# The late features' ids on ScalarE's queue, and another order of half tiles, products and z

**Trace summary.** One profiled execution on the slowest core, in us unless ns is written; L12 is line 12 of the kernel. 1 busy time (PEld: TensorE's weight loads), 2 busy tenths in 40 slices (PEclk: granted clock), 3 DMA queues, 4 the chain that ended last, 5 costly groups with the idle time before them and its releaser, 6 DMA issues.

```text
span 416.1 us, 8058 instructions
## 1 busy us (share of the span) xinstructions
PE 342.5 (82%) x3338; PEld 278.9 (67%) x3338; DVE 255.9 (62%) x208; ACT 202.3 (49%) x300; POOL 235.3 (57%) x255
## 2 busy tenths in 40 slices
PE   2999974098689988998989889989897198996877
PEld 1677863076579757865877579757884187984765
DVE  6899900297971896299817971899169395180100
ACT  5898742104355635652557355524582215553531
POOL 6777773047725777777647777777477600670000
PEclk9999997578899999999999999999999779998989
DMA  7857978539863895797748858877479542485230
GB/s 187 212 155 187 176 47 55 103 92 270 222 195 100 218 249 163 112 239 191 220 130 216 229 165 166 175 218 233 134 183 249 136 134 74 93 232 163 45 69 12
DMA packets 70455, 67.10 MB, mean 161 GB/s; under 512 B 42466, under 2 KB 57391, under 8 KB 70419
## 3 DMA queue, kind: packets, MB, share of 16 engines
q1 hardware_dynamic: 60723, 50.10, 46.1%
q0 software_dynamic: 7936, 16.27, 19.9%
q10 hardware_dynamic: 1760, 0.22, 0.3%
HBM read 48.47 MB, written 18.10 MB: 160 GB/s over the span
## 4 chain that ended last, share of the span: by engine, by line
PE 47%; DMA 17%; SPq 12%; DVE 10%; issue 9%; ACT 4%; ACTq 0%; DVEq 0%
PE emb_ps L688 11%; PE emb_ps L690 10%; PE gram_ps L718 9%; DVE onehot L861 8%; PE mlp_ps L735 7%; PE mlp_ps L744 6%; SPq L452 5%; DMA ids_b<-ids_onehot 5%; DMA products<-gram 4%; DMA moved<-halves 4%; DMA halves<-flips 3%; DMA h<-tbl_rows 2%; PE emb_ps L699 2%; SPq L489 2%; SPq L528 2%
## 5 line engine op out<-in xcount | busy, mean ns | idle before, releaser
L656 POOL DMA_INDIRECT rows<-tbl_rows,idx x248 | 234.5, 945 | 138.5 <-issue 72.2
L861 DVE TENSOR_TENSOR onehot<-ids_b,row_id 125x2048 fp32r<-125x2048 int32 x76 | 168.5, 2272 | 56.1 <-DMA ids_b<-ids_onehot 28.6
L688 PE MATMUL emb_ps<-onehot,table_hi 125*128 125x512 f32 (+1 forms) x416 | 159.2, 392 | 47.4 <-DVE onehot L861 40.3
L690 PE MATMUL emb_ps<-onehot,table_lo 125*128 125x512 f32 (+1 forms) x416 | 153.3, 378 | 0.0
L688 PEld LDWEIGHTS emb_ps<-onehot,table_hi 125*128 125x128 f32 x416 | 81.8, 197 | 78.3 <-issue 28.7
L690 PEld LDWEIGHTS emb_ps<-onehot,table_lo 125*128 125x128 f32 x416 | 81.8, 197 | 12.4
L718 PE MATMUL gram_ps<-emb 128*54 128x54 f32 x2048 | 59.3, 216 | 12.6 <-ACT gram L1046 8.4
L718 PEld LDWEIGHTS gram_ps<-emb 128*54 128x54 f32 x2048 | 55.3, 132 | 19.4 <-ACT gram L1046 9.4
L1027 ACT COPY emb<-moved 128x1024 f32<-128x1024 f32 (+1 forms) x21 | 42.3, 2015 | 47.9 <-DMA moved<-halves 47.6
L1046 ACT COPY gram<-gram_ps 118x432 f32<-118x432 f32 x64 | 32.6, 521 | 47.6 <-PE gram_ps L718 39.6
L995 ACT COPY held<-emb_ps 128x256 f32<-128x256 f32 x40 | 15.0, 375 | 71.7 <-PE emb_ps L690 71.6
(11 more groups left out here) (53 smaller groups left out, 132.6 us busy)
## 6 DMA issues: line engine op xcount, KB each, us to landing
halves<-flips SPq DMA_DIRECT2D x21, 512.0 KB
moved<-halves SPq DMA_DIRECT2D x84, 128.0 KB
ids_b<-ids_onehot SPq DMA_DIRECT2D x33, 256.0 KB, 5.7
products<-gram SPq DMA_DIRECT2D x28, 216.0 KB, 4.7
gram<-tbl_rows SPq DMA_DIRECT2D x9, 480.0 KB
rows<-tbl_rows,idx POOLq DMA_INDIRECT x248, 4.7
h<-tbl_rows SPq DMA_DIRECT2D x4, 480.0 KB
z<-products SPq DMA_DIRECT2D x14, 126.0 KB
```

Source lines behind the costliest of these rows:

```text
L656: pool.indirect_dma_start(out=rows[:, bank_number(p, t, n) % ROW_BANKS, f - first, :], out_offset=None, in_=gathered_tables[f], in_offset= ...
L688: nc.tensor.matmul(ps[:, 0:width], table_hi[0:ROWS, table, j, :], columns[:, c, :], start=j == 0, stop=False)
L690: last = nc.tensor.matmul(ps[:, 0:width], table_lo[0:ROWS, table, j, :], columns[:, c, :], start=False, stop=j == ROWS_PER - 1)
L861: nc.vector.tensor_tensor(onehot[0:ROWS, seq % ONEHOT_RING, 0:own * width].rearrange("p (j b) -> p j b", b=width), *operands, ALU.is_equal ...
```

**Old kernel.**

- timed runs, median of 3: 421.89 us (421.54 to 422.41)
- profiled execution: 417.94 us, its span 416.1 us
- PE busy: 342.5 us (82%)
- DVE busy: 255.9 us (62%)
- POOL busy: 235.3 us (57%)
- ACT busy: 202.3 us (49%)
- DMA, mean over the span: 161 GB/s

**Reference program.**

```
e = stack([tbl_f[ids[:, f]] for f in range(27)], axis=1)     # 2048 x 27 x 128
z = einsum('bnd,bmd->bnm', e, e)[:, i < j]                    # 2048 x 351
h = concatenate([z, dense_ctx], axis=1)                       # 2048 x 367
h = maximum(h @ W_top1 + b_top1, 0)                           # 512
h = maximum(h @ W_top2 + b_top2, 0)                           # 256
y = h @ W_top3                                                # 1
```

**Change tried.** Four things are altered. `store_late_ids` is taken out of SyncE's list and put into ScalarE's, ahead of `place_held(2)`; each of its transfers now runs through the 128 samples outermost and the two pairs within, on both sides. The load of late table one (`load_late_table(0)`) is issued at the end of SyncE's cycle 5, behind the first half of cycle 6 and ahead of a store of y, in place of the beginning of cycle 6; ScalarE rounds the late tables before lookups 1 and 3 of cycle 6 in place of 2 and 4, VectorE makes the second rest before piece 10 in place of 9, and flips `(6, 1, 0)` after all 14 pieces in place of before piece 8. In each cycle SyncE stores the half `(p, 0, 1)` ahead of the products of the pair before and loads it ahead of late table two and z. ScalarE's `take_half(p, 1, 0)` moves from before the products of tile 0 to before those of tile 1, behind `place_dense` and the turned banks.

```diff
--- before.py
+++ after.py
@@ -111,10 +111,10 @@
 FLIPPED_HALVES = [(p, t, n // HALF_BANKS) for p, t, n in FLIPPED if n % HALF_BANKS == 0]
 TURNED_BY = {bank: n + 1 for n, bank in enumerate(TURNED)}
 FLIPPED_BY = {bank: n + 1 for n, bank in enumerate(FLIPPED)}
-PIECES_BEFORE_FLIP = [0] + [8] * (PAIRS - 2) + [6]
-LATE_SPLITS = [6, 9]
+PIECES_BEFORE_FLIP = [0] + [8] * (PAIRS - 3) + [14, 6]
+LATE_SPLITS = [6, 10]
 HALF_AFTER = 4
-LATE_ROUNDS = [2, 4]
+LATE_ROUNDS = [1, 3]
 HALF_NUMBER = {half: n for n, half in enumerate(FLIPPED_HALVES)}
 
 
@@ -445,16 +445,6 @@
                                  halves[number % 2, :, b, :].rearrange("(q p) x -> p q x", p=BLOCK)
                                  ).then_inc(half_moved, 16)
 
-            def store_late_ids():
-
-                for n in range(len(LATE)):
-                    for t in range(TILES):
-                        sp.dma_start(
-                            late_ids[n:n + 1, :].rearrange("k (p t b) -> t (k p) b", t=TILES, b=P)[t],
-                            ids_rows[LATE_PAIR:PAIRS, :, :].rearrange(
-                                "a p (t f) -> f t a p", t=TILES)[LATE_SLOT + n, t],
-                            allow_slow_non_contiguous=True).then_inc(late_ids_stored, 16)
-
             def load_late_table(n):
                 if n == 0:
 
@@ -557,7 +547,6 @@
             for dst, src in ((w1_sb[:], w1), (w2_sb[:], w2)):
                 sp.dma_start(dst, src).then_inc(weights_loaded, 16)
             load_dense(0)
-            store_late_ids()
             for i in lookups_of(1)[:IDS_SLOTS]:
                 load_ids(i)
             store_half(1, 0, 0)
@@ -565,16 +554,14 @@
 
             for p in range(1, PAIRS):
                 ids, ahead = lookups_of(p)[IDS_SLOTS:], lookups_of(p + 1)[:IDS_SLOTS] if p < LAST else []
-                if p == LATE_PAIR:
-                    load_late_table(0)
                 for i in ids[0:2]:
                     load_ids(i)
+                store_half(p, 0, 1)
                 store_products(p - 1)
-                store_half(p, 0, 1)
+                load_half(p, 0, 1)
                 if p == LATE_PAIR:
                     load_late_table(1)
                 load_z(p - 1)
-                load_half(p, 0, 1)
                 load_dense(p)
                 for i in ids[2:]:
                     load_ids(i)
@@ -589,6 +576,8 @@
                 if p < LAST:
                     store_half(p + 1, 0, 0)
                     load_half(p + 1, 0, 0)
+                    if p == LATE_PAIR - 1:
+                        load_late_table(0)
                     store_y(p - 1)
             store_tile(0)
             load_tile_z(0)
@@ -1027,6 +1016,16 @@
                 nc.scalar.copy(emb[:, t, :, first:first + size].rearrange("d (q j) f -> d q j f", j=BLOCK),
                                moved[:, :, 0:size, :].rearrange("d q f j -> d q j f")).then_inc(half_placed, 1)
 
+            def store_late_ids():
+
+                for n in range(len(LATE)):
+                    for t in range(TILES):
+                        act.dma_start(
+                            late_ids[n:n + 1, :].rearrange("k (p t b) -> t b (k p)", t=TILES, b=P)[t],
+                            ids_rows[LATE_PAIR:PAIRS, :, :].rearrange(
+                                "a p (t f) -> f t p a", t=TILES)[LATE_SLOT + n, t],
+                            allow_slow_non_contiguous=True).then_inc(late_ids_stored, 16)
+
             def round_late(n):
 
                 act.wait_ge(late_loaded, (n + 1) * 16 * len(TABLE_PARTS))
@@ -1080,6 +1079,8 @@
                 if n == 0:
                     finish_onehot(0)
             for p in range(PAIRS):
+                if p == 2:
+                    store_late_ids()
                 place_held(p)
                 if p > 0:
                     take_half(p, 0, 0)
@@ -1110,7 +1111,6 @@
                         act.wait_ge(late_split, len(LATE))
                     for m in range(M1):
                         take_layer1(chunk, m)
-                    take_half(p, 1, 0)
                 if p == 0:
 
                     act.wait_ge(table_split, NO * GRAM_BANKS)
@@ -1120,6 +1120,7 @@
                 if p > 0:
                     for n in range(HALF_BANKS, TURN_BANKS):
                         take_turned(p, 1, n)
+                    take_half(p, 1, 0)
                 take_gram(p, 1)
 
             act.wait_ge(gram_taken, PAIRS * PAIR_GRAMS)
```

**Outcome.** The edit saved 8.3% of the run time.

The changed kernel takes 387.58 us (median of three runs, 385.11 to 388.18) against 421.89: a ratio of 0.917 (0.911 to 0.923). The forecast was 381, in a range of 370 to 399. The profiled execution took 388.18 us with a span of 386.4; the sum had 377.2 for it, 11.0 us less than it took.

| us | before | sum made for after | after |
|---|---|---|---|
| cycle 1 begins at | 82.95 | 62.5 | 62.17 |
| cycle 1 | 51.4 | 43.25 | 43.1 |
| cycle 2 | 39.9 | 39.35 | 44.3 |
| cycle 3 | 44.8 | 43.75 | 43.0 |
| cycle 4 | 39.9 | 38.85 | 38.6 |

The account below looks back on a forecast made before the run. The start was held bound by SyncE's queue, later cycles mostly by TensorE and VectorE in turn. Terms 20.4 + 7.1 - 0.5 + 6.3 + 7.4 = 40.7 us off 421.89 gave 381, range 370 to 399.

Parts of the forecast that it names:

- only the start is gained: Rival: later cycles give nothing, with GpSimd's 39.7 us a cycle holding those of five lookups; 395 us, chance 0.17.
- The start, 20.4 us: Before cycle 1: late ids leave SyncE's queue, so TensorE starts at 62.5 instead of 82.95; bounds 14.5 and 20.4.
- the first rival: Gaps among pair 0's products stay, so cycle 1 starts at 68.4, 6 us less gained; 387 us, chance 0.17.
- Cycle 1, 7.1 us: Cycle 1 becomes an ordinary cycle of six lookups, 51.4 - 44.3 = 7.1 us gained; bounds 4 to 7.1.
- The late ids on ScalarE's queue, a loss of 0.5 us: Cycle 2: four issues of 3.0 us covered by three banks, transfer 2.2 us over 16 engines; upper bound 34.3 us.
- Two signs that I had named against me: Forecast no DMA rate dip at cycle 2's start; called itself wrong if layer 1 waits for z in cycles 2 to 6.
- The moved jam: Rival: single elements, not layout, set the time, so cycle 2 loses what the start gains; 412 us, chance 0.08.
- the slower case: Rival: an element costs twice as much in the new layout, cycle 2's jam lasts 68.6 us; 446 us, chance 0.03.
- The moved copy, 6.3 us: Cycles 1 to 6: TensorE's products stop waiting for ScalarE's half copy, 1.05 us each; bounds 0 to 8.4.
- Cycle 6, 7.4 and 1.05 us: Earlier half load removes VectorE's 7.19 us wait and a 1.29 flip, less 1.1 for late table two; 1.05 from the copy.
- Cycle 7, nothing: z comes 5.65 us later but layer 1 runs unbroken, 5.21 us, so no change; bounds loss 5.65, gain 1.
- GpSimd: Next in line to bound: 39.7 us a cycle, costed at nothing, taking back at most 1 us per cycle of five lookups.

Follow-up runs that it names:

- experiment 3: Kernel before with only the late ids' new layout (samples outermost), still at their old place on SyncE's queue: 389.52 us, ratio 0.926.
- experiment 4: Kernel before with the late ids on SyncE cut into eight transfers of 128 numbers, four blocks of 32 samples outermost: 396.47 us, single run.
- Experiment 2: Changed kernel with the late ids still on ScalarE's queue but in the old layout, two pairs outermost: 413.11 us, ratio 0.981.
- experiments 9 and 10: Changed kernel with late ids back on SyncE in the new layout and SyncE's old order: copy late 375.10 us (again 377.97), copy early 387.49.
- experiment 8: Changed kernel with only `take_half(p, 1, 0)` put back ahead of tile 0's products: 403.09 us, ratio 0.959.
- experiment 10: Changed kernel with late ids back on SyncE in the new layout, SyncE's old order, and `take_half(p, 1, 0)` before tile 0's products: 387.49 us, ratio 0.923.
- experiment 11: Changed kernel with late ids back on SyncE in the new layout, SyncE's new order in cycles 1 to 5, old in 6 and 7: 373.51 us, ratio 0.876.
- experiment 1: Changed kernel with the late ids back at their old place on SyncE's queue, keeping the new layout: 381.81 us, ratio 0.907.

**Why the prediction came out as it did.**

The median lies in the range, yet 387.58 is nearly as close to the rival "only the start is gained" (395) as to the forecast (381). The range was made wide for two rivals, and neither of them is what took the 11 us, so that it held is in part luck.

**The start, 20.4 us: right in size, and the cause was half of it.** It measured 20.8. The gaps among the products of pair 0 went with the jam, but for 0.74 us in experiment 3, which settles the first rival. But the prediction put the gain down to the queue that the stores left, and used the layout only to argue that they would not jam the next one. Experiment 3 gets 19.6 of it with the layout alone; leaving the queue adds about a microsecond at most.

**Cycle 1, 7.1 us: right.** Experiment 3, which changes nothing else, has 51.4 - 44.3 = 7.1.

**The late ids on ScalarE's queue, a loss of 0.5 us: the term that was mis-sized.** It is 44.3 - 38.6 = 5.7 us. The four issues were as foreseen. What failed is the reckoning from packet time: 35 us over 16 engines, so 2.2. Packet time came out at 0.043 x 16 x 14 = 9.6 us by the queue's row (the 35 us held part of the `ids_b` loads too, so the two are not quite alike). Far more than 2.2 us passed until the late ids had landed, some 11, and the term had no price for what travels beside. Two signs that I had named against me are there: the dip of the DMA rate, and, with 0.72 us in cycle 2, layer 1 waiting for z. The Trainium skill, "DMA: Bandwidth & Descriptors", section "Why a DMA increments its semaphore by 16 and not by 1", by which the jam would be an eighth, an estimated 4.3 us, agrees in direction: experiment 4 orders the holds by the outermost number as its rule does, and ScalarE's hold falls from 26.37 to 3.45 us, near an eighth. In the size of the jam it does not: from the first issue at 105.36 until the rate recovers past 115 us it is twice that and more.

**The moved jam and the slower case: priced, then kept away by the layout.** Experiment 2 fulfils the condition of the first: 413.11 against 412. The slower case wanted an element to cost more in the new layout; it costs less.

**The moved copy, 6.3 us: right for the wait it names, too low as a size.** ScalarE is gone from what the products wait for, and cycles 3 and 4 are 0.75 and 0.25 us below the sum. But taken back it costs 12.4 us by medians under the order of before, above the upper bound of 8.4; only cycles 2 and 4, with 1.2 and 1.3, are seen to agree with the 1.05 (experiments 9 and 10). Under the new order it costs 15, nearly all of it in cycles 2 and 4, where ScalarE then waits for a later half (experiment 8); the sum had no such tie between the two edits.

**Cycle 6, 7.4 and 1.05 us: 4.1 measured.** The step that failed is "late table two right behind the half's load: I allow 1.1 us". SyncE reached the half's load at 286.36, held by the products' issue of 5.47, and took 3.16 for it; the table landed near 296.4. I had priced the wait on VectorE alone, 1.1; it is 2.78 there, 4.16 on TensorE, and then TensorE runs at half its clock for 5.9 us. With the order of before the cycle is 49.4 us, within 0.5 of the sum: the gain that I expected from the half's earlier load comes without it, and the new order took half of it back. Which edits give it was not taken apart; experiment 10, with the copy early, has 53.4, so by these two profiles the moved copy is 3.7 of it.

**Cycle 7, nothing: a loss of 2.6.** Its bound of 5.65 was worked out, and I took the value near nothing, because layer 1, unbroken, would take 5.21 us. It took 8.48 (348.83 to 357.3, granted clock 0.64 there), as TensorE had stood 6.85 us before it. The order of before brings the wait back to 1.52 and the stage to 52.6, 2.0 better than the kernel before.

**GpSimd and "only the start is gained": not so.** Cycles 3 and 4 together last 81.6 us with 65 gathers; they came out below the sum.

Two of the three misses, cycles 6 and 7, are in part one mistake: I priced a late transfer by the idle time that it adds, and not by the slower matmuls behind the gap. In cycle 6 the idle time itself was priced too low as well.

**What to carry to other kernels.**

Where a small transfer of single numbers holds a queue, look at its outermost dimension before its place: two lines of layout were worth 27.9 of the 29.7 us of span here. Do not move such a transfer beside the busiest exchange of a loop because its issue is short; put it where nothing waits for a landing. When a transfer is pulled forward in a queue, list what is now behind it in each cycle, the last ones above all: an order that did no harm in five cycles (experiment 11) cost 4.3 and 3.9 us in the last two (experiment 1 against 11), and choosing it by cycle gave the best version.

**What the runs showed of the hardware.**

A transfer of 256 numbers on ScalarE's queue, 1 KB, was 9.6 to 12.6 us in flight whether one was issued or four (9.6 to 13.1), and half tiles stored beside it landed after 11.2 and 11.68 us, against a median of 4.2. On SyncE's queue at the start the same four land after 6.7 to 9.7 us while the rate stays above 110 GB/s (experiment 1). The transfers beside them slow down too: a gather's packet took 0.46 us in cycle 2 of the change and 0.23 in experiment 1, though the late ids' own packets are only 4.3% of the engines' time. Whether this is the queue or the transfers that were under way beside it stays open: the same stores from SyncE's queue in cycle 2 were not tried.

The queue's hold and the time in flight follow different things: with 128 numbers outermost ScalarE was held 3.45 us for four transfers that were 9.6 to 13.1 us in flight, and 0.56 us for one that was as long in flight. How long those of the old layout were in flight, no view here shows.
